# Swin attention of a ViT tower: both images in each 32-row quadrant, one normalisation per four tiles, one 128x128 output projection

## The chip, the cores and the metric

One Trainium2 chip, all 8 cores. Each core runs the same program on 2 of the 16 images, with no traffic between cores. The time is device microseconds of the slowest core, the median over runs. All data is float32.

## What is computed

The tower cuts each 224x224 image into 56x56 patches of 4x4, embeds them in 64 channels, runs two Swin blocks (window attention, then a feed-forward part), adds a class token, runs four layers of linear attention and a mixture of experts. The change touches only the window attention of the two Swin blocks and the weights that it reads:

```python
def _swin_block(x, p, shift, rpi, amask):
    ...
    xw = _window_partition(h)                      # windows of 7x7 = 49 tokens, 64 per image
    ...
    q, k, v = (qkv[0], qkv[1], qkv[2])             # 8 heads of 8 channels
    attn = jnp.einsum('bhnd,bhmd->bhnm', q * SCALE, k)
    attn = attn + p['rpb'][rpi].transpose(2, 0, 1)[None]
    ...
    attn = jax.nn.softmax(attn, axis=-1)
    o = jnp.einsum('bhnm,bhmd->bhnd', attn, v).transpose(0, 2, 1, 3).reshape(B_, N, C)
    o = o @ p['proj_w'].T + p['proj_b']
```

## The kernel before

The two images of a core lie in the two halves of the 128 partitions, channels by tokens. A tile of the attention is one window position, of both images at once; a block has NG = 64 tiles in 8 strips of 8. The order of each engine's work is written out by hand as a loop over slots i, in `swin_attention`, with semaphores between the engines. The work on one tile g is spread over the slots:

- slot g, PE: scores of all 8 heads of both images in one 128x128 product with 392 columns (L680). DVE adds the bias (L830) and takes the row maxima (L834); POOL subtracts them (L875).
- slot g+1, ACT: exponential (L763). POOL, two slots ahead, writes the next masked keys (L870).
- slot g+3, PE: four 128x128 transposes of the probabilities, two heads each (L688); ACT copies them out as `probT` (L776). In `probT` the 128 partitions are two heads x 64 keys, and the columns are image 0 (49 of 64), image 1.
- slot g+4, PE: values (L744) and sums (L749). For each of 4 head pairs j, the result lies in the 32 partitions of quadrant j of banks 6 and 7. `vb` holds for each image and head pair 32 stationary columns, of which 16 hold values and 16 are zero, so half the rows of a quadrant stay empty. Image 0 and image 1 lie beside each other in the columns. The sums, with 0/1 columns as the stationary operand, take both images in one product of 98 columns. A bank holds two tiles: 196 columns of values and 196 of sums.
- DVE, slot g+4 of every odd tile: reciprocal of the 196 columns of sums (L848), product with the 196 columns of values into `osb` (L853), for two tiles.
- every fourth slot: 8 small products with the window's tokens give the values of 4 tiles (L727), ACT copies them into `vb` (L786). Once per strip: queries (L697, ACT L795), keys (L701, ACT L804), and the output projection in slot 8s+14 (L719): two products of 64 stationary columns, one per image, each with 392 columns of `osb`, into the two halves of bank 0. ACT copies it out (L813) and POOL adds it to the residual stream (L882). The last strip's projection comes after the last tile, behind four variance products of the next layer norm (L708).

The projection's bias gets the value bias through a 1-column product (L669) ahead of the loop. The weights are folded once at the start by `fold_products` (PE) and `fold_stored` (ACT), between the products of the first layer norm.

Each float32 product shows in the trace as 2 weight loads and 2 matmuls, each transpose as 1 and 1.

## Time and profile before

| | us |
|---|---|
| median of 3 runs | 938.79 (938.26 to 939.06) |
| the profiled execution, its own time | 937.43 |
| span of its slowest core (core 6) | 935.4 |
| spans of its 8 cores | 930.4 to 935.4 |
| attention loop of block 1 (core 6), about | 55 to 200 |
| attention loop of block 2, about | 242 to 385 |

| engine | busy us | share of the span |
|---|---|---|
| PE | 871.4 | 93% |
| DVE | 612.9 | 66% |
| ACT | 602.0 | 64% |
| POOL | 387.0 | 41% |

PE is TensorE's matmuls and PEld its weight loads, DVE is VectorE, ACT ScalarE, POOL GpSimd. The profile is of one execution, on the slowest core. A share over the whole span mixes the stages; what counts for a change of the attention is what PE and DVE do inside the two loops. The ends of matmuls are modelled, so the distance between two starts tells more than a matmul's duration.

### The profile page before, as it was taken

The page shows a single profiled execution, that of the slowest core. Times are in us where ns is not written, and L with a number is a line of the kernel's source. Part 1 is how long each engine was busy: PE and PEld are TensorE (multiplying, and loading weights), DVE is VectorE, ACT ScalarE, POOL GpSimd, SP SyncE. Part 2 cuts the span into 40 slices and gives each one's busy share as a digit, 9 for nine tenths or more (in the row PEclk, how much of TensorE's full clock was granted, in tenths as well). Part 3 has the DMA queues.
Part 4 walks back from the last instruction along what each step waited for, and adds up shares of the span by engine and source line. Part 5 has one row for each costly group of instructions (what it writes and reads, how often), then busy time and mean ns, then how long its engine had stood idle before and what let it go on. Part 6 is the DMA issues. An engine that isn't in the chain of part 4 may idle for free.

```text
span 935.4 us, 20160 instructions; the slowest of 8 cores (930.4 to 935.4 us)
## 1 busy us (share of the span) xinstructions
PE 871.4 (93%) x7678; PEld 474.5 (51%) x7678; DVE 612.9 (66%) x1104; ACT 602.0 (64%) x1190; POOL 387.0 (41%) x464
## 2 busy tenths in 40 slices
PE   6989999999899999899899899999989988989995
PEld 3446666643466666444753574484467443333332
DVE  4458888964688889638573674666367455766563
ACT  2466766687666666775777667777666764446552
POOL 2078778720878888203430060051015001345453
PEclk9899999999999999999999999999999997999997
DMA  3150000000000000002000000000000000000000
GB/s 76 20 160 2 2 2 2 2 2 1 2 3 2 3 2 2 2 1 56 1 1 1 2 1 1 1 2 1 0 2 1 1 1 1 9 9 10 18 10 17
DMA packets 16980, 10.09 MB, mean 11 GB/s; under 512 B 14965, under 2 KB 15605, under 8 KB 16726
## 3 DMA queue, kind: packets, MB, share of 16 engines
q1 hardware_dynamic: 16494, 8.71, 3.8%
q8 instruction: 63, 1.03, 0.5%
q14 instruction: 31, 0.25, 0.1%
q10 hardware_dynamic: 392, 0.09, 0.0%
HBM read 7.04 MB, written 1.61 MB: 9 GB/s over the span
## 4 chain that ended last, share of the span: by engine, by line
PE 82%; DVE 6%; ACT 6%; issue 2%; POOL 2%; DMA 1%; SPq 0%; POOLq 0%; DVEq 0%; ACTq 0%
PE bank L680 10%; PE bank L230 8%; PE bank L388 8%; PE bank L378 7%; PE bank L1601 5%; PE bank L1582 5%; PE bank L688 5%; PE bank L744 4%; PE bank L1151 3%; PE bank L1162 2%; PE bank L1065 2%; PE bank L727 2%; PE bank L749 2%; PE bank L1140 2%; PE bank L1282 2%
## 5 line engine op out<-in xcount | busy, mean ns | idle before, releaser
L875 POOL TENSOR_TENSOR ssb<-ssb,smax 128x392 f32<-128x392 f32 x128 | 107.8, 843 | 53.8 <-DVE smax L834 53.8
L763 ACT ACTIVATE prob<-ssb 128x392 f32<-128x392 f32 x128 | 69.0, 539 | 92.6 <-POOL ssb L875 90.5
L680 PE MATMUL bank<-kbd,qbd 128*128 128x392 f32 x256 | 118.9, 549 | 3.1 <-issue 3.0
L870 POOL TENSOR_TENSOR kbd<-ksb,headmask 128x392 f32<-128x392 f32 x128 | 108.4, 848 | 0.9 <-ACT ksb L804 0.9
L249 ACT ACTIVATE rs<-bank,rows 128x396 f32<-128x396 f32 (+1 forms) x128 | 74.3, 591 | 53.5 <-PE bank L230 49.8
L230 PE MATMUL bank<-KS,spread 128*128 128x396 f32 (+1 forms) x240 | 100.6, 544 | 8.2 <-ACT KS L243 2.8
L1242 POOL TENSOR_TENSOR qs<-raw,qm 99x512 f32<-99x512 f32 x16 | 17.2, 1077 | 207.3 <-DVE qm L1212 207.3
L1630 ACT ACTIVATE hid<-bank,mv 128x396 f32<-128x396 f32 x128 | 68.6, 588 | 52.2 <-PE bank L1582 52.0
L848 DVE RECIPROCAL rcp<-bank 128x196 f32<-128x196 f32 x64 | 88.3, 1380 | 17.4 <-PE bank L749 16.8
L1678 POOL TENSOR_TENSOR pos<-pos 128x396 f32<-128x396 f32 x56 | 57.6, 1029 | 66.6 <-DVE pos L1664 66.3
L688 PEld LDWEIGHTS bank<-ident,prob 128*128 128x128 f32 x512 | 63.4, 141 | 40.9 <-issue 23.0
L406 ACT ACTIVATE hid<-bank,lv 128x396 f32<-128x396 f32 x128 | 64.7, 596 | 21.8 <-PE bank L378 21.8
L688 PE MATMUL bank<-ident,prob 128*128 128x128 f32 x512 | 77.2, 273 | 0.0
L776 ACT ACTIVATE probT<-bank 128x512 f32<-128x512 f32 x128 | 74.3, 582 | 2.3 <-PE bank L688 1.5
L834 DVE TENSOR_REDUCE smax<-ssb 128x8 f32<-128x392 f32 x128 | 71.8, 561 | 4.4
L230 PEld LDWEIGHTS bank<-KS,spread 128*128 128x128 f32 x240 | 44.3, 202 | 58.5 <-issue 17.1
L415 DVE SCALAR_TENSOR_TENSOR Y<-bank,lv,Y 128x396 f32<-128x396 f32 x32 | 20.2, 630 | 75.2 <-PE bank L388 75.2
L1582 PE MATMUL bank<-XN,w1f 64*128 64x396 f32 x256 | 63.1, 569 | 1.0 <-ACT hid L1630 1.0
L1601 PE MATMUL bank<-hid,mw 128*64 128x396 f32 x256 | 58.8, 539 | 0.0
L1659 DVE COPY pos<-bank 128x396 f32<-128x396 f32 x64 | 36.5, 570 | 31.2 <-PE bank L1595 31.1
L378 PE MATMUL bank<-XN,lw 64*128 64x396 f32 x256 | 53.1, 518 | 1.6 <-ACT hid L406 1.6
L1664 DVE SCALAR_TENSOR_TENSOR pos<-bank,mv,pos 128x396 f32<-128x396 f32 x64 | 40.3, 630 | 19.1 <-PE bank L1601 18.2
(224 smaller groups left out, 1723.8 us busy)
## 6 DMA issues: line engine op xcount, KB each, us to landing
lw<-in_lin_w SPq DMA_DIRECT2D x4, 512.0 KB, 10.2
pos<-in_positions SPq DMA_DIRECT2D x1, 1584.0 KB, 10.6
out<-raw SPq DMA_DIRECT2D x14, 99.0 KB
tw<-in_tok_w SPq DMA_DIRECT2D x2, 512.0 KB, 4.5
rel<-in_rpb_rev SPq DMA_DIRECT2D x49, 3.1 KB, 2.5
mw<-in_moe_w SPq DMA_DIRECT2D x1, 520.0 KB
w1f<-in_moe_w SPq DMA_DIRECT2D x1, 512.0 KB
KS<-in_patches SPq DMA_DIRECT2D x1, 392.0 KB, 5.5
```

The costliest lines, as they stand in the source:

```text
L230: pe.matmul(banks[var_banks[k % NV]][:, 0:width], spread[:, :], square_of(k), start=True, stop=True).then_inc(s_var, 1)
L249: act.activation(rs[:, (it * CH + k) % RS, 0:width], banks[var_banks[k % NV]][:, 0:width], ACT.Abs_reciprocal_sqrt, bias=eps).then_inc(s_r ...
L378: pe.matmul(up_bank(n)[:, 0:width], w1[h * C:(h + 1) * C, j * P:(j + 1) * P], XN[h * C:(h + 1) * C, k * width:(k + 1) * width], start=True ...
L388: last = pe.matmul(banks[4 + k % 2][h * C:(h + 1) * C, 0:width], w2[:, j * C:(j + 1) * C], hid[:, 4 * (k % 2) + 2 * j + h, 0:width], start ...
L680: pe.matmul(banks[1 + i % 2][:, 0:HEADS * WIN], qbd[:, (i // NW) % 2, i % NW, :], kbd[:, i % 4, :, :], start=True, stop=True).then_inc(sa[ ...
L688: last = pe.transpose(banks[3 + g % 2][:, j * P:(j + 1) * P], prob[:, g % 3, 2 * j:2 * j + 2, :], ident[:, :])
L776: act.activation(probT[:, g % 2, :, :].rearrange("p a b -> p (a b)"), banks[3 + g % 2][:, :], ACT.Copy).then_inc(sa["tev"], 1)
L848: dve.reciprocal(rcp[:, q % 2, :], o[:, 4 * WIN:8 * WIN]).then_inc(sa["rcp"], 1)
L870: pool.tensor_tensor(kbd[:, g % 4, :, :], k.unsqueeze(1).broadcast_to([P, HEADS, WIN]), headmask[:, :].unsqueeze(2).broadcast_to([P, HEADS ...
L875: pool.tensor_tensor(ssb[:, i % 3, :, :], ssb[:, i % 3, :, :], smax[:, i % 3, :].unsqueeze(2).broadcast_to([P, HEADS, WIN]), ALU.subtract) ...
L1582: pe.matmul(banks[UP[i % 4]][:, 0:CW], w1f[h * C:(h + 1) * C, e * P:(e + 1) * P], XN[h * C:(h + 1) * C, k * CW:(k + 1) * CW], start=True, ...
L1601: last = pe.matmul(banks[4 + m % 2][h * C:(h + 1) * C, 0:CW], mw[:, MW["w2"] + e * C:MW["w2"] + (e + 1) * C], hid[:, (g - 1 + h) % 8, :], ...
```

## The change

- The 32 stationary columns of a head pair are now different for the two images: image 0 has its 16 value columns in the first half, image 1 in the second (`HALF = 16`), zeros elsewhere. The products of the two images are added up in the same 32 rows and the same 49 columns: the first with `start`, the second on top of it. `vb` gets an offset of 16 columns for image 1.
- The sums go the same way, with two constants, one per image, so they take 8 products of 49 columns instead of 4 of 98.
- 196 columns of values and 196 of sums now hold four tiles, not two. Reciprocal and product on DVE, of the same size, come once per four tiles: 32 of each instead of 64. PE waits for them at every fourth tile only. The banks still alternate.
- `osb` has one plane, not two, and the projection is one product with 128 stationary columns, whose weights hold each image's rows in their place. The bias product is one too. The fold turns all 128 rows and 128 columns of the projection's weights.

```diff
-            osb = sbt("osb", [P, 2, 2, STRIP])
+            osb = sbt("osb", [P, 2, STRIP])
-            vb = sbt("vb", [P, 8, 2, HEADS // 2, QUAD])
+            vb = sbt("vb", [P, 8, VSTEP])
...
-                        fold_products(pe, n, tw[:, n, :], tw[0:C, n, TW["p"]:TW["p"] + P], C, tv[:, n, TV["p"]:TV["p"] + 2])
+                        fold_products(pe, n, tw[:, n, :], tw[:, n, TW["p"]:TW["p"] + P], P, tv[:, n, TV["p"]:TV["p"] + 2])
...
+                def values_of(g, h, j):
+                    return vb[:, g % 8, h * P + j * QUAD:h * P + (j + 1) * QUAD]
+
+                def ones_of(g, h, j):
+                    return sums[:, h, :]
...
-                            for h in range(2):
-                                last = pe.matmul(banks[0][h * C:(h + 1) * C, 0:STRIP], tw[:, it, TW["p"]:TW["p"] + C],
-                                                 osb[:, s % 2, h, :], start=True, stop=True)
-                            last.then_inc(sa["pj"], 1)
+                            pe.matmul(banks[0][:, 0:STRIP], tw[:, it, TW["p"]:TW["p"] + P],
+                                      osb[:, s % 2, :], start=True, stop=True).then_inc(sa["pj"], 1)
...
-                            if g >= 4 and g % 2 == 0:
-                                pe.wait_ge(sa["nrm"], at("nrm", NG // 2, g // 2 - 2))
-                            o = banks[6 + g // 2 % 2]
-                            for h in range(2):
-                                a = h * 2 * WIN + g % 2 * WIN
-                                for j in range(HEADS // 2):
-                                    pe.matmul(o[j * QUAD:(j + 1) * QUAD, a:a + WIN], vb[:, g % 8, h, j, :],
-                                              probT[:, g % 2, j, h * C:h * C + WIN], start=True, stop=True)
-                            d = o[:, 4 * WIN:8 * WIN].rearrange("p (h w n) -> p h w n", h=2, w=2)
-                            for j in range(HEADS // 2):
-                                pt = probT[:, g % 2, j, :].rearrange("p (h n) -> p h n", h=2)
-                                last = pe.matmul(d[j * QUAD:(j + 1) * QUAD, :, g % 2, :], sums[:, :], pt[:, :, 0:WIN],
-                                                 start=True, stop=True)
+                            if g >= 8 and g % 4 == 0:
+                                pe.wait_ge(sa["nrm"], at("nrm", NG // 4, g // 4 - 2))
+                            o = banks[6 + g // 4 % 2]
+                            for a, of_image in ((g % 4 * WIN, values_of), ((4 + g % 4) * WIN, ones_of)):
+                                for h in range(2):
+                                    for j in range(HEADS // 2):
+                                        last = pe.matmul(o[j * QUAD:(j + 1) * QUAD, a:a + WIN], of_image(g, h, j),
+                                                         probT[:, g % 2, j, h * C:h * C + WIN],
+                                                         start=(h == 0), stop=(h == 1))
                             last.then_inc(sa["av"], 1)
...
-                        if 0 <= g < NG and g % 2 == 1:
+                        if 0 <= g < NG and g % 4 == 3:
```

How it moves PE's instructions, first at the first projection of block 1 (slot 14); the names are those of the loop above, `bank0` is the projection's, 6 and 7 are those of values and sums. Before:

```order
L680 MATMUL bank1<-kbd,qbd 128x392 [waits att_add,att_kbd]
L688 MATMUL bank4<-ident,prob 128x128 [waits att_tev,att_exp]
L688 MATMUL bank4<-ident,prob 128x128 x3
L719 MATMUL bank0<-osb,tw 64x392 [waits att_kev,att_nrm]
L719 MATMUL bank0<-osb,tw 64x392
L744 MATMUL bank7<-probT,vb 32x49 [waits att_nrm,att_vev,att_tev]
L744 MATMUL bank7<-probT,vb 32x49 x7
L749 MATMUL bank7<-probT,sums 32x2x49 x4
```

And the same slot in the changed kernel:

```order
L687 MATMUL bank1<-kbd,qbd 128x392 [waits att_add,att_kbd]
L695 MATMUL bank4<-ident,prob 128x128 [waits att_tev,att_exp]
L695 MATMUL bank4<-ident,prob 128x128 x3
L725 MATMUL bank0<-osb,tw 128x392 [waits att_kev,att_nrm]
L749 MATMUL bank6<-probT,vb 32x49 [waits att_vev,att_tev]
L749 MATMUL bank6<-probT,vb 32x49 x7
L749 MATMUL bank6<-probT,sums 32x49 x8
```

The place of the projection is the same; it is one product, and four products of 98 columns have become eight of 49. Now DVE at the end of block 1, from slot 61 on. Before:

```order
L848 RECIPROCAL rcp<-bank6 128x196 [waits att_av]
L853 TENSOR_TENSOR osb<-bank6,rcp 128x2x98 [waits att_pj,att_rcp]
L830 SCALAR_TENSOR_TENSOR ssb<-bank1,rel 128x392 [waits att_exp,att_s]
L834 TENSOR_REDUCE smax<-ssb 128x8 [waits att_add]
L830 SCALAR_TENSOR_TENSOR ssb<-bank2,rel 128x392 [waits att_exp,att_s]
L834 TENSOR_REDUCE smax<-ssb 128x8 [waits att_add]
L848 RECIPROCAL rcp<-bank7 128x196 [waits att_av]
L853 TENSOR_TENSOR osb<-bank7,rcp 128x2x98 [waits att_rcp]
L842 TENSOR_TENSOR KS<-X 128x392 [waits att_residual_0] x2
L848 RECIPROCAL rcp<-bank6 128x196 [waits att_av]
L853 TENSOR_TENSOR osb<-bank6,rcp 128x2x98 [waits att_rcp]
L842 TENSOR_TENSOR KS<-X 128x392 [waits att_residual_0] x2
```

And in the changed kernel, the same four rows of scores and all that follows to the loop's end:

```order
L834 SCALAR_TENSOR_TENSOR ssb<-bank1,rel 128x392 [waits att_exp,att_s]
L838 TENSOR_REDUCE smax<-ssb 128x8 [waits att_add]
L834 SCALAR_TENSOR_TENSOR ssb<-bank2,rel 128x392 [waits att_exp,att_s]
L838 TENSOR_REDUCE smax<-ssb 128x8 [waits att_add]
L852 RECIPROCAL rcp<-bank6 128x196 [waits att_av]
L857 TENSOR_TENSOR osb<-bank6,rcp 128x196 [waits att_pj,att_rcp]
L846 TENSOR_TENSOR KS<-X 128x392 [waits att_residual_0] x4
L852 RECIPROCAL rcp<-bank7 128x196 [waits att_av]
L857 TENSOR_TENSOR osb<-bank7,rcp 128x196 [waits att_rcp]
```

The reciprocals of slots 61 and 65 are gone; those of slots 63 and 67 have stayed where they were, as has every second one through the loop (slots 7, 11, 15 and so on), while those of slots 5, 9, 13 and so on are gone.

## Rows read from the trace of the kernel before

**Rows 1.** The page: busy time, chain by engine; then spans of the cores.

```profile
PE 871.4 (93%) x7678; PEld 474.5 (51%) x7678; DVE 612.9 (66%) x1104; ACT 602.0 (64%) x1190; POOL 387.0 (41%) x464
...
PE 82%; DVE 6%; ACT 6%; issue 2%; POOL 2%; DMA 1%; SPq 0%; POOLq 0%; DVEq 0%; ACTq 0%
...
core 1: 930.4 us, clock 0.983
core 6: 935.4 us, clock 0.976
```

**Rows 2.** Busy time by stretch: length, then each engine's busy us, clock, DMA.

```profile
92.00:109.00 17.00, 17.00 (x276) 10.49 (x271) 14.76 (x24) 11.77 (x24) 13.43 (x17) 1.00 0.01 2
```

**Rows 3.** Groups by line and form, 50 to 390: busy us, mean ns, idle before.

```profile
L848 DVE RECIPROCAL rcp<-bank 128x196 f32<-128x196 f32 x64 | 88.3, 1380 | 17.4 <-PE bank L749 16.8
...
L853 DVE TENSOR_TENSOR osb<-bank,rcp 128x196 f32<-128x196 f32 x64 | 23.2, 362 | 2.2
```

**Rows 4.** Timeline of PE, slot 11 (keys): start, duration, line, count.

```profile
77.73 0.60 PE L688 MATMUL bank<-ident,prob 128*128 128x128 f32 x4
78.16 0.82 PE L701 MATMUL bank<-XN,tw 128*128 128x392 f32 x2
78.92 0.38 PE L744 MATMUL bank<-probT,vb 128*32 128x49 f32 x16
```

**Rows 5.** Timeline of PE, slot 14 (projection).

```profile
84.32 0.60 PE L688 MATMUL bank<-ident,prob 128*128 128x128 f32 x4
84.85 0.88 PE L719 MATMUL bank<-osb,tw 128*64 128x392 f32 x4
85.66 0.38 PE L744 MATMUL bank<-probT,vb 128*32 128x49 f32 x16
```

**Rows 6.** Timeline of PE, narrow windows in one tile: duration grows with the count.

```profile
181.51 0.93 PE L680 MATMUL bank<-kbd,qbd 128*128 128x392 f32 x2
...
182.80 0.25 PE L744 MATMUL bank<-probT,vb 128*32 128x49 f32 x4
...
182.80 0.38 PE L744 MATMUL bank<-probT,vb 128*32 128x49 f32 x16
183.00 0.27 PE L749 MATMUL bank<-probT,sums 128*32 128x98 f32 x4
...
183.00 0.35 PE L749 MATMUL bank<-probT,sums 128*32 128x98 f32 x8
183.28 0.93 PE L680 MATMUL bank<-kbd,qbd 128*128 128x392 f32 x2
```

**Rows 7.** Chain of waits around slots 5 to 8 of block 1.

```profile
66.80 1.39 DVE rcp L848
...
69.72 0.85 POOL ssb L875
...
71.04 0.58 ACT probT L776
```

**Rows 8.** Timeline of PEld: weight loads that waited for ACT, and one that didn't.

```profile
69.72 0.24 PEld L744 LDWEIGHTS bank<-probT,vb 128*32 128x32 f32 x16 [0.17 <-issue]
...
71.67 0.24 PEld L744 LDWEIGHTS bank<-probT,vb 128*32 128x32 f32 x16 [0.34 <-ACT probT L776]
...
184.75 0.24 PEld L744 LDWEIGHTS bank<-probT,vb 128*32 128x32 f32 x16 [0.34 <-ACT probT L776]
```

**Rows 9.** Timeline of block 2's end: POOL's residual part between two subtractions.

```profile
376.68 1.28 POOL L882 TENSOR_TENSOR X<-X,psb 128x343 f32<-128x343 f32 x3
...
376.96 0.56 DVE L834 TENSOR_REDUCE smax<-ssb 128x8 f32<-128x392 f32 x1
...
377.92 0.84 POOL L875 TENSOR_TENSOR ssb<-ssb,smax 128x392 f32<-128x392 f32 x1
```

**Rows 10.** Timeline of PE at block 1's end: variance products, then the last projection.

```profile
199.08 0.49 PE L708 MATMUL bank<-KS,spread 128*128 128x392 f32 x1
199.50 0.88 PE L719 MATMUL bank<-osb,tw 128*64 128x392 f32 x4
```

More of the change, by code:

```diff
@@ L46 @@
 QUAD = 32
+HALF = QUAD // 2
 NW = GRID // WS
@@ L130, in vit_tower @@
         headmask = sb("headmask", [P, HEADS])
-        sums = sb("sums", [P, QUAD])
+        sums = sb("sums", [P, 2, QUAD])
         lw = sb("lw", [P, LAYERS, LW_N])
@@ L424, in vit_tower @@
         block = ctx.enter_context(nc.Block())
+        VSTEP = 2 * (P + HALF)
         with ExitStack() as tok:
@@ L468, in _ @@
                     sp.dma_start(headmask[:, :], t["headmask"]).then_inc(s_id, 16)
-                    sp.dma_start(sums[:, :], t["sums"]).then_inc(s_id, 16)
+                    sp.dma_start(sums[:, :, :], t["sums"]).then_inc(s_id, 16)
                     load_swin(1)
@@ L553, in _ @@
                 def _(pool):
-                    for m in (qbd[:, :, :, :], prob[:, :, :, :], vb[:, :, :, :, :]):
+                    for m in (qbd[:, :, :, :], prob[:, :, :, :], vb[:, :, :]):
                         pool.memset(m, 0.0).then_inc(s_tc, 1)
@@ L583, in stored_fold @@
                     if i in (6, 8):
-                        fold_stored(act, (i - 6) // 2, tw[:, (i - 6) // 2, :], C)
+                        fold_stored(act, (i - 6) // 2, tw[:, (i - 6) // 2, :], P)
                 def split_fold(dve, k):
@@ L667, in _ @@
                             pe.wait_ge(s_rs, (norms + 1) * CH)
-                            for h in range(2):
-                                last = pe.matmul(banks[6][h * C:(h + 1) * C, 0:1], tw[:, it, TW["p"]:TW["p"] + C],
-                                                 tv[:, it, TV["v"]:TV["v"] + 1], start=True, stop=True)
-                            last.then_inc(sa["pb"], 1)
+                            pe.matmul(banks[6][:, 0:1], tw[:, it, TW["p"]:TW["p"] + P],
+                                      tv[:, it, TV["v"]:TV["v"] + 1], start=True, stop=True).then_inc(sa["pb"], 1)
                         if 0 <= i < NG:
@@ L783, in _ @@
                             for e in range(2):
-                                o = vb[e * C:(e + 1) * C, 4 * (n % 2):4 * (n % 2) + 4, :, :, e * HD:(e + 1) * HD]
-                                v = banks[5][e * C:(e + 1) * C, 0:4 * C].rearrange("p (x d) -> p x d", d=HD)
-                                last = act.activation(o.rearrange("p w i j d -> p (w i j) d"), v, ACT.Copy)
+                                o = vb[e * C:(e + 1) * C, 4 * (n % 2):4 * (n % 2) + 4, :]\
+                                    .rearrange("p w (i x) -> p (w i) x", i=2)[:, :, 0:P]\
+                                    .rearrange("p w (j c) -> p w j c", c=QUAD)[:, :, :, e * HD:(e + 1) * HD]
+                                v = banks[5][e * C:(e + 1) * C, 0:4 * C]\
+                                    .rearrange("p (w j d) -> p w j d", j=HEADS // 2, d=HD)
+                                last = act.activation(o, v, ACT.Copy)
                             last.then_inc(sa["vev"], 1)
@@ L1734, in diagonal, with by_quadrant @@
     return o
-def by_quadrant(a):
+def by_quadrant(a, image):
     o = np.zeros((HEADS // 2, QUAD, a.shape[1]), a.dtype)
-    o[:, :2 * HD] = a.reshape(HEADS // 2, 2 * HD, a.shape[1])
+    o[:, image * HALF:(image + 1) * HALF] = a.reshape(HEADS // 2, HALF, a.shape[1])
     return o.reshape(P, a.shape[1])
@@ L1763, in constants @@
     c["headmask"] = twice(np.kron(np.eye(HEADS, dtype=np.float32), np.ones((HD, 1), np.float32)))
-    sums = np.ones((2, C, QUAD), np.float32)
-    sums[0, :, HD:2 * HD] = 0.0
-    sums[1, :, 0:HD] = 0.0
-    c["sums"] = sums.reshape(P, QUAD)
+    sums = np.zeros((2, C, 2, QUAD), np.float32)
+    for e in range(2):
+        for image in range(2):
+            a = image * HALF + e * HD
+            sums[e, :, image, a:a + HD] = 1.0
+    c["sums"] = sums.reshape(P, 2, QUAD)
     region = np.zeros((2, WS), np.int32)
@@ L1815, in laid_out @@
         w.append(np.concatenate([diagonal(qkv[:, :C]), diagonal(qkv[:, C:2 * C]), *by_head,
-                                 twice(g("w1")[l].T), twice(by_quadrant(g("proj_w")[l].T).T), twice(g("w2")[l])], axis=1))
+                                 twice(g("w1")[l].T), np.concatenate([by_quadrant(g("proj_w")[l].T, image).T for image in range(2)], axis=0), twice(g("w2")[l])], axis=1))
         b = g("qkv_b")[l]
@@ L1819, in laid_out @@
         v.append(np.concatenate([both(g("n1g")[l]), spread_out(g("n1b")[l]), both(g("n2g")[l]), spread_out(g("n2b")[l]),
-                                 both(g("proj_b")[l], g("b2")[l], b[:C], b[C:2 * C]), by_quadrant(b[2 * C:, None]),
+                                 both(g("proj_b")[l], g("b2")[l], b[:C], b[C:2 * C]), by_quadrant(b[2 * C:, None], 0) + by_quadrant(b[2 * C:, None], 1),
                                  f1.reshape(2, P).T], axis=1))
```

15 lines of the change are left out of this document (6 added, 9 removed).

## The prediction, made before the changed kernel ran

> **What bounds the kernel now.** I read the page first: PE is busy for 93% of the span and holds 82% of the chain that ended last; DVE holds 6% [rows 1]. That is an average, so I then took busy time by stretch inside the attention loop: in 17 us in the middle of block 1, PE is busy for all 17.00, DVE for 14.76, POOL for 13.43, at the full granted clock [rows 2]. So inside the loops PE has no gaps to fill, and DVE, though at 87%, runs in its shadow. What the change takes from DVE is worth something only where PE waits for DVE's work. What it does to PE's own stream counts in full. That splits the work into four: PE's projection, PE's values and sums, PE's few waits, and the ends of the loops.
>
> **The projection.** It falls from two products with 64 stationary columns to one with 128. By counting, half of it is gone. The timeline says otherwise. From the transposes (start 84.32) to the values (start 85.66) the projection's slot takes 1.34 us [rows 5]. The keys' product has the form that the projection will have (128 stationary columns, 392 moving), stands between the same neighbours, and takes 78.92 - 77.73 = 1.19 us [rows 4]. So the two 64-wide halves already run side by side in the array, and what goes is 0.15 us, not half. There are 7 in the stream of each block: 14 x 0.15 = 2.1 us. The last of each block follows the variance products: it starts 0.42 us after the last of them [rows 10], where like products follow each other at about 0.33 (the keys' two matmuls last 0.82 together, one lasts 0.49, as the one in rows 10 does); so 0.09 us of start goes and 0.88 - 0.82 = 0.06 of length [rows 4, 10], again 0.15. It stands on the chain, since ACT copies it before it takes up the next norm: 0.3 us for two. Together **-2.4 us**. Lower bound of the gain: nothing, if the step from 64 to 32 stationary columns was cheaper than that from 128 to 32 will be; upper: 2.7.
>
> **Values and sums on PE.** 16 matmuls of 49 columns and 8 of 98 become 32 of 49: 784 + 784 columns become 1568, the same. The question is whether short ones are paid by their columns. Narrow windows show it: matmuls go in sets of four, one per quadrant. From 4 to 16 of the 49-column ones the duration grows from 0.25 to 0.38, 0.043 us a set; one set more of 98 columns adds 0.35 - 0.27 = 0.08 [rows 6]. Before: 2 x 0.08 = 0.16 for the sums; after 4 x 0.043 = 0.17. With rounding a tile costs between nothing and 0.013 us more, times 128 tiles: 0 to 1.7 us. Since 98 columns at the pace of 49 would be 0.087, nearer to equal, I take 0.005: **+0.6 us**. The second image's product adds to what the first has just written; but the two matmuls of every float32 product do the same already, the second onto the first, at full pace. Issue: a tile gets 16 more PE records in the same 1.77 us (183.28 - 181.51, the scores of two tiles in a row, a plain slot). Those of one tile already start in sets of four within 0.2 us [rows 6], so I cost it at nothing.
> The Trainium skill (TensorEngine Tiling (Array Packing), Instruction Overhead) says the opposite for short moving operands: a matmul carries about 60 cycles, so that one column takes as long as 60. By that rule, as an estimate, 16 x 60 = 960 cycles would stand in place of 8 x 98 = 784, and four side by side at 2.4 GHz would make +18 ns a tile, +2.3 us in all. The rows above show 49 columns at half the price of 98, with no such floor.
>
> **What DVE gives up.** 32 of 64 reciprocals at 1.38 and 32 of 64 products at 0.36 [rows 3]: 32 x 1.74 = 56 us of DVE. PE does not see them, with two exceptions. First, in slots 5 and 57 a reciprocal (66.80, 1.39 us) holds up the next scores on DVE, these the subtraction on POOL (69.72), this the exponential on ACT, and ACT works in order, so the copy of an older tile's probabilities (71.04) comes late [rows 7]. PE's load for the values then sat idle for 0.34 us where it usually sits for 0.17, which is the change of tile form [rows 8]. There are four such places, two per block (the rows show block 1's). Slots 5 and 57 are just the ones whose reciprocals go; those that stay, in slots 7, 11 and so on to 59, cause no wait today, because a slot with a query, key or projection product lies behind them. 4 x 0.17 = **-0.7 us** (0 to -0.7). Second, at the end of block 2 the reciprocal of slot 61 delays POOL's subtraction for tile 62, and with it the residual part (376.68 to 377.96). That one then holds up the last subtraction (377.92), whose maxima were ready at 376.96 + 0.56 = 377.52 [rows 9]. With the reciprocal gone this chain is 0.4 us shorter, and the last score product is next. I take **-0.3 us** (0 to -0.4). In block 1 the residual part is one instruction, and I take nothing. The last reciprocal stays, but the one of slot 65 ahead of it goes; next in line there is PE with its eight variance matmuls, so nothing more.
> No new wait: PE now waits for DVE at every fourth tile, for a group that ended four tiles before; the projection of slot 8s+14 needs the product of slot 8s+11, as before.
>
> **At nothing.** The `vb` copies on ACT keep size and count; another step between columns should not matter, and ACT has over 5 us of 17 free [rows 2]. The bias product lies ahead of the loop, where PE waits for the first keys. The fold gains 64 columns in two products and two copies. At 0.33 us for 392 columns one matmul gets 0.05 longer, about 0.2 us over both folds, beside the first norm; the same weights then need no half-height product. From -0.2 to +0.3, taken as 0.
>
> **Sum.** -2.4 + 0.6 - 0.7 - 0.3 = -2.8 us. On the profiled execution's own time, 937.4, that is 934.6. That execution was 1.4 below the median of the runs shown, so on the median I put 938.8 - 2.8 = **936.0 us**. With the terms' bounds the likeliest case reaches from 935.0 to 936.9.
>
> **Rivals.**
> - *The gain is given back in the stream.* The projection saves less than 0.15 because the change of form comes back elsewhere in the slot, or the sums cost their upper bound: 938.8 - 2.8 + 1.7 = 937.7, or without the projection's term 938.4. For it: the projection's 0.15 is read from a neighbour, not from itself. Against: same neighbours, same form. Within 0.2% of before.
> - *Slower: the second image waits for the first.* If adding onto the same columns makes PE wait until the first image's set has come out, each tile pays twice. The price is what follows the last sums set now: from 183.00 to 183.28, less two sets of 0.08, 0.12 us [rows 6]. 128 x 2 x 0.12 = 31 us, 967. It decides from 0.037 us a tile on (2.8 + 1.9 over 128). Against: float32 products add onto themselves at full pace. A weaker form is that of short matmuls that are not paid by columns: a 49-column set of sums at the 0.08 of a 98-column one makes 2 x 0.08 x 128 = 20 us, 956. Rows 6 speak against it, but only for values, not for sums; the rule named above would be a part of it.
> - *More than I count.* If the relieved DVE and POOL also shorten the first slots, where the chain goes through reciprocal, scores and subtraction [rows 7], a microsecond per block might go: 934.0.
> - *The clock decides.* Cores run the same program in 930.4 (mean clock 0.983) to 935.4 us (0.976) [rows 1]. The time is that of the slowest. A shift of 3 us in where the clock falls on it can cover the whole effect: 936.0 give or take 1.5.
>
> **Chances.** My forecast 0.58; given back or covered by the clock, 936.9 to 940.7, 0.26; more than counted 0.08; slower 0.08 (0.04 for the wait between images, 0.02 for unpaid short matmuls, 0.02 for the clock). A measurement of this kernel can tell about 0.2%, 1.9 us, from no change; my forecast lies just beyond that. So faster 0.65, same 0.27, slower 0.08. For 8 in 10 the range goes from 934.4 (part of the larger gain) to 938.6 (most of what is given back).
>
> **What would show it.** In the profile after: the projection's slot should take 1.19 us from transposes to values, not 1.34 (otherwise the first term is wrong). A plain slot should stay at 1.77 to 1.78 (over 1.80: the second term). The values' loads should not wait 0.34 us for ACT in slots 8 and 60. In block 2 the last subtraction should follow its maxima directly. DVE's busy time should fall from 613 to about 557 us with PE's nearly unchanged, which is the point: 56 us off an engine that is not the bound, for some 1 us.

## The result, and the profile after

The changed kernel takes 933.36 us, the median of runs from 932.07 to 934.07. The kernel before took 938.92 beside it. The ratio is 0.9941, 95% interval 0.9922 to 0.9961: faster by 5.5 us, where I had forecast 2.8. The time lies just below my range. In some executions the cores of one die run at a lower granted clock and take longer: ratios and averages over executions leave these out, medians do not, and where the two differ I go by the ratio. The profiled execution took 932.07 us. Its page, then the spans of its cores, against [rows 1]:

```profile
span 930.1 us, 22072 instructions; the slowest of 8 cores (925.1 to 930.1 us)
PE 865.7 (93%) x8666; PEld 485.7 (52%) x8666; DVE 561.3 (60%) x1040; ACT 603.5 (65%) x1190; POOL 388.3 (42%) x464
...
core 3: 930.1 us, clock 0.980
...
core 5: 925.1 us, clock 0.986
```

On the slowest core of each, DVE's busy time fell by 52 us, PE's by 6. To see where the time went, I took the start of the same instruction on all 8 cores of both traces and averaged, since each core's clock falls at other places:

| from, to | before, us | after, us | difference |
|---|---|---|---|
| start, first query product of block 1 | 50.2 | 46.9 | -3.3 |
| to the scores of the third tile | 9.4 | 8.5 | -0.9 |
| to the last projection of block 1 | 140.5 | 139.3 | -1.2 |
| to the scores of the third tile of block 2 | 45.1 | 45.2 | +0.1 |
| to the last projection of block 2 | 141.0 | 139.3 | -1.7 |
| to the end | 546.6 | 549.1 | +2.5 |
| all | 932.8 | 928.3 | -4.5 |

The two attention loops give -2.9, the size that I had counted. The surprise is the first two lines, -4.2 together. The change touches little ahead of the first query product: one product in each of the two folds, its copy, and what is loaded and cleared.

**The start.** Busy time by stretch on core 6, in columns: us, busy PE, PEld, DVE, ACT, POOL with their counts, the granted clock of PE, DMA share and GB/s. Before:

```profile
core 6 of [0, 1, 2, 3, 4, 5, 6, 7], span 935.4 us
...
26.00:32.00 6.00, 4.59 (x18) 2.54 (x18) 1.76 (x5) 2.40 (x6) 0.00 (x0) 0.92 0.10 5
32.00:38.00 6.00, 6.00 (x13) 3.61 (x13) 1.49 (x5) 1.01 (x2) 0.00 (x0) 0.51 0.11 6
```

After:

```profile
core 6 of [0, 1, 2, 3, 4, 5, 6, 7], span 929.1 us
...
26.00:32.00 6.00, 4.54 (x20) 2.84 (x20) 1.76 (x5) 2.45 (x6) 0.00 (x0) 1.00 0.10 5
32.00:38.00 6.00, 6.00 (x20) 3.48 (x19) 3.96 (x10) 3.57 (x8) 0.00 (x0) 1.00 0.10 6
```

PE is busy for all of 32 to 38 us in both, but before it does so at about half the clock (0.51, the 1.2 GHz level), with 13 matmuls where after there are 20 at 2.4 GHz. A busy PE is not a fast PE, and PE's busy share of 93% cannot show this. Every core of the kernel before has such a stretch between 30 and 40 us, 3.4 or 6.8 us long; no core of the changed one has. A second such stretch lies in the table's next row, behind 50 us: cores of before spend 4.3 us on average at half clock there, cores of after 1.7. The timeline of PE over both folds says which product differs. Before, core 6:

```profile
24.64 0.43 PE L321 MATMUL bank<-turn,tw 64*128 64x64 f32 x2
25.00 0.70 PE L324 MATMUL bank<-tw,fold 128*128 128x256 f32 x2
...
29.44 0.91 PE L320 MATMUL bank<-tw,fold 128*128 128x384 f32 x2 [1.41 <-ACT tw L335]
...
32.89 1.65 PE L569 MATMUL bank<-XN,pe_a 128*128 128x392 f32 x2
```

After, core 6:

```profile
24.67 0.39 PE L322 MATMUL bank<-turn,tw 128*128 128x128 f32 x2
24.90 0.60 PE L325 MATMUL bank<-tw,fold 128*128 128x256 f32 x2
...
29.28 0.91 PE L321 MATMUL bank<-tw,fold 128*128 128x384 f32 x2 [1.46 <-ACT tw L336]
...
31.61 0.91 PE L572 MATMUL bank<-XN,pe_a 128*128 128x392 f32 x2
```

The wait of PE behind the first fold is almost the same in both, 1.41 and 1.46 us. After it, L569 takes 1.65 us for two matmuls before, and L572 0.91 after. The fold product itself, with twice the rows and twice the columns, is even shorter: 0.23 us to the next start in place of 0.36. The half-height one costs more than its columns. The Trainium skill (TensorEngine Tiling (Array Packing), Key Properties) says that changing the tiling mode drains TensorE. The trace agrees with it: the product of another tile form than its neighbours takes 0.13 us more.

**The loops.** Timeline of PE after, core 3, around a projection in block 1, against [rows 5], then the end of the block, against [rows 10]:

```profile
79.03 0.93 PE L687 MATMUL bank<-kbd,qbd 128*128 128x392 f32 x2
79.79 0.60 PE L695 MATMUL bank<-ident,prob 128*128 128x128 f32 x4
80.23 0.82 PE L725 MATMUL bank<-osb,tw 128*128 128x392 f32 x2
80.98 0.38 PE L749 MATMUL bank<-probT,vb 128*32 128x49 f32 x16
...
81.47 0.93 PE L687 MATMUL bank<-kbd,qbd 128*128 128x392 f32 x2
...
83.24 0.93 PE L687 MATMUL bank<-kbd,qbd 128*128 128x392 f32 x2
...
193.90 0.82 PE L725 MATMUL bank<-osb,tw 128*128 128x392 f32 x2
```

From the transposes (79.79) to the values (80.98) the projection's slot takes 1.19 us, as forecast; [rows 5] had 1.34. The plain slot is 83.24 - 81.47 = 1.77 us. Averaged over a block it went from 1.772 to 1.777. The slots with a projection went from 2.581 to 2.438.

The two slots per block in which PE waited 0.34 us for ACT [rows 8] are plain ones now. PEld after, core 3, where [rows 8] has its last row:

```profile
177.61 0.24 PEld L749 LDWEIGHTS bank<-probT,vb 128*32 128x32 f32 x16 [0.17 <-issue]
179.38 0.24 PEld L749 LDWEIGHTS bank<-probT,vb 128*32 128x32 f32 x16 [0.17 <-issue]
```

And the end of block 2, against [rows 9]. Timeline of all engines, core 3:

```profile
369.49 1.29 POOL L884 TENSOR_TENSOR X<-X,psb 128x343 f32<-128x343 f32 x3 [0.25 <-ACT psb L817]
...
370.20 0.56 DVE L838 TENSOR_REDUCE smax<-ssb 128x8 f32<-128x392 f32 x1
...
370.84 0.84 POOL L877 TENSOR_TENSOR ssb<-ssb,smax 128x392 f32<-128x392 f32 x1
```

The subtraction starts 0.08 us after its maxima are ready (370.76); before it was 0.40. The residual part ends at 370.78, so it is next in line, level with the maxima.

DVE by line, core 3, against [rows 3]:

```profile
L852 DVE RECIPROCAL rcp<-bank 128x196 f32<-128x196 f32 x32 | 44.1, 1377 | 7.2 <-PE bank L749 7.2
...
L857 DVE TENSOR_TENSOR osb<-bank,rcp 128x196 f32<-128x196 f32 x32 | 11.6, 362 | 1.1
```

### The profile page after: what moved, and what is told of

Read it like the earlier page. It is cut to its first block, busy times and chain, and to the rows that moved or that the text cites. A ratio compares the mean times of both kernels' runs of the same rounds, so it can differ in the third digit from the quotient of the medians.

```text
span 930.1 us, 22072 instructions; the slowest of 8 cores (925.1 to 930.1 us)
## 1 busy us (share of the span) xinstructions
PE 865.7 (93%) x8666; PEld 485.7 (52%) x8666; DVE 561.3 (60%) x1040; ACT 603.5 (65%) x1190; POOL 388.3 (42%) x464
## 4 chain that ended last, share of the span: by engine, by line
PE 84%; ACT 6%; DVE 5%; issue 2%; POOL 2%; POOLq 0%; DVEq 0%; ACTq 0%
PE bank L687 12%; PE bank L231 8%; PE bank L389 8%; PE bank L379 7%; PE bank L749 7%; PE bank L695 6%; PE bank L1603 5%; PE bank L1584 5%; PE bank L1153 3%; PE bank L1164 3%; PE bank L1067 2%; PE bank L732 2%; PE bank L1142 2%; PE bank L1284 2%; ACT KS L1074 2%
## 5 line engine op out<-in xcount | busy, mean ns | idle before, releaser
L834 DVE SCALAR_TENSOR_TENSOR ssb<-bank,rel 128x392 f32<-128x392 f32 x64 | 36.0, 562 | 39.8 <-PE bank L687 39.8
L834 DVE SCALAR_TENSOR_TENSOR ssb<-bank,bias 128x392 f32<-128x392 f32 x64 | 35.9, 562 | 39.7 <-PE bank L687 39.7
```

The lines of the kernel that those rows point to most:

```text
L834: dve.scalar_tensor_tensor(sv.rearrange("p h m -> p (h m)"), banks[1 + i % 2][:, 0:HEADS * WIN], QSCALE, window, ALU.mult, ALU.add)\
```

## The experiments

The question was whether the 3 to 4 us at the start came with the fold product, through the clock, or had another cause, and whether the counted terms hold one by one. Every ratio is against runs of the kernel before on the same chip.

**1. The fold as before, in the changed kernel.**

```diff
-                        fold_products(pe, n, tw[:, n, :], tw[:, n, TW["p"]:TW["p"] + P], P, ...)
+                        fold_products(pe, n, tw[:, n, :], tw[0:C, n, TW["p"]:TW["p"] + P], C, ...)
...
-                        fold_stored(act, (i - 6) // 2, tw[:, (i - 6) // 2, :], P)
+                        fold_stored(act, (i - 6) // 2, tw[:, (i - 6) // 2, :], C)
```

> The changed kernel with the fold of the projection's weights as it was before: a product of 64 rows by 128 stationary columns with 64 moving columns, and 64 columns stored. The second 64 weight columns stay unfolded, so the output is not the reference's; every instruction after the fold has the size it has in the changed kernel. Theory A (the 2.7 us that the forecast missed come from TensorE's clock at the start: before, all eight cores stand at half the granted clock at about 31 to 38 us, after the change none does, because the fold's product now fills the array): the drop at about 31 us comes back on most cores, the first score product of the third tile comes about 4 us later than in the changed kernel, and the time is about 936, 2.5 to 3 us above it. Theory B (the clock at the start fell as it did by the phase of that one execution or through something else in the change, DVE's relief or the smaller program): no drop at 31 us, time within 1 us of the changed kernel's 933.4.

Measured: 937.65 us, ratio 0.9981 (0.9971 to 0.9990). Most of the gain is gone. The stretch at half clock between 30 and 40 us is back on 6 of 8 cores. The loops stay as short as in the changed kernel (plain slots 1.777 us, slots with a projection 2.437). Busy time by stretch, core 6:

```profile
26.00:32.00 6.00, 4.58 (x17) 2.46 (x16) 1.76 (x5) 2.40 (x6) 0.00 (x0) 0.91 0.10 5
32.00:38.00 6.00, 6.00 (x13) 3.54 (x13) 1.48 (x5) 1.01 (x2) 0.00 (x0) 0.52 0.10 5
```

**2. The wide fold alone, in the kernel before.**

```diff
-                        fold_products(pe, n, tw[:, n, :], tw[0:C, n, TW["p"]:TW["p"] + P], C, ...)
+                        fold_products(pe, n, tw[:, n, :], tw[:, n, TW["p"]:TW["p"] + P], P, ...)
```

> The kernel before with one edit: the fold's product for the projection takes all 128 rows and gives 128 columns, of which the first 64 are stored as before, so what is computed stays the same. Theory A: the clock drop at about 31 us goes on all cores and the time falls by 2.5 to 3 us to about 936, with the attention loops as long as before (projection slot 2.58 us, plain slot 1.77 us). Theory B: the drop stays and the time is that of the kernel before, 938.8 within 0.5.

Measured: 934.71, ratio 0.9949 (0.9936 to 0.9961), with nothing of the attention changed. No core has a stretch at half clock before 50 us, and the scores of the third tile start at 55.4 us (59.6 before, 55.4 after). The loops take what they took: 140.5 and 140.9. Core 6:

```profile
26.00:32.00 6.00, 4.59 (x20) 2.74 (x20) 1.76 (x5) 2.40 (x6) 0.00 (x0) 1.00 0.10 5
32.00:38.00 6.00, 6.00 (x20) 3.50 (x19) 4.35 (x11) 3.91 (x9) 0.00 (x0) 1.00 0.10 6
```

So the smallest edit of the change, which I had costed at nothing, brings 4.8 us when made alone (0.0051 of 939.8). With experiment 1 there are now all four combinations, as ratios to the kernel before:

| | fold of 64 rows, 64 columns | fold of 128 rows, 128 columns |
|---|---|---|
| attention as before | 1 | 0.9949 |
| attention changed | 0.9981 | 0.9941 |

Read along the rows, the fold brings 4.8 or 3.8 us. Read down the columns, all the other edits together bring 1.8 or 0.8 us (each ratio has an interval of 1 to 2 us to either side), though they take 2.9 us off the loops. The next section comes back to that.

**3. Rows or columns of the fold product?** Two more kernels, each with one half of the fold's edit undone. 128 rows with 64 moving columns:

```diff
-                        fold_products(pe, n, tw[:, n, :], tw[:, n, TW["p"]:TW["p"] + P], P, ...)
+                        fold_products(pe, n, tw[:, n, :], tw[:, n, TW["p"]:TW["p"] + P], C, ...)
...
-                        fold_stored(act, (i - 6) // 2, tw[:, (i - 6) // 2, :], P)
+                        fold_stored(act, (i - 6) // 2, tw[:, (i - 6) // 2, :], C)
```

> The changed kernel, with the fold product of the projection weights over all 128 rows, but of 64 moving columns, and a copy of 64: the other half of the projection's weights stays unfolded, which changes the output and no other instruction. Theory A, what keeps the clock up at 31 us is the longer stream (64 columns more in each of the two float32 passes): the half-clock stretch at 31 to 39 us comes back on most cores, as with the fold product of before (937.65 us there), 936 to 938. Theory B, it is the full height of the operand (128 rows in place of 64): no stretch at 31 us, and the time of the changed kernel, 933.3. The sum of counted terms has no difference between the two: 933.3 as well.

64 rows with 128 moving columns:

```diff
-                        fold_products(pe, n, tw[:, n, :], tw[:, n, TW["p"]:TW["p"] + P], P, ...)
+                        fold_products(pe, n, tw[:, n, :], tw[0:C, n, TW["p"]:TW["p"] + P], P, ...)
```

> The counterpart: 128 moving columns as in the changed kernel, but only 64 rows of weights, so that the second 64 weight columns come out as zero (the output is changed, no other instruction is). Theory A (length of the stream): no half clock at 31 us, 933.3. Theory B (height): half clock at 31 to 39 us on most cores, 936 to 938.

Measured: 934.57, ratio 0.9950 (0.9935 to 0.9965), for the full height; 938.16, ratio 0.9996 (0.9987 to 1.0006), for the half height. Theory A, the length of the stream, falls. With everything of the change in place but 64 rows in this one product, the whole gain is gone. Cores with a half clock before 45 us in the profiled execution:

| fold product, rows x moving columns | kernels profiled | cores with the stretch |
|---|---|---|
| 64 x 64 (before) | 1 | 8 of 8 |
| 64 x 64 (in the changed kernel) | 1 | 6 of 8 |
| 64 x 128 | 1 | 4 of 8 |
| 128 x 64 | 1 | 1 of 8 |
| 128 x 128 | 10 | 0 of 80 |

The stretch comes on some cores and not on others, and the largest difference goes with the height; one core of eight is too few to say what the columns do. A product of 64 rows is also one of another tile form than its neighbours, so these runs do not tell its height from the change of form, and why the clock falls behind it stays open. A mere shift in time does not bring the stretch back: in the two kernels of experiment 5, below, the folds start 0.5 us later, and none of their 16 cores has it. Timeline of PE in the half-height kernel, core 1:

```profile
30.61 0.48 PE L322 MATMUL bank<-turn,tw 64*128 64x128 f32 x2
31.02 0.76 PE L325 MATMUL bank<-tw,fold 128*128 128x256 f32 x2
```

It takes 0.41 us to the next start, for the same 128 columns that take 0.23 at full height.

**4. The projection as two products of 64 stationary columns again.**

```diff
-                            pe.matmul(banks[0][:, 0:STRIP], tw[:, it, TW["p"]:TW["p"] + P],
-                                      osb[:, s % 2, :], start=True, stop=True).then_inc(sa["pj"], 1)
+                            for h in range(2):
+                                last = pe.matmul(banks[0][h * C:(h + 1) * C, 0:STRIP],
+                                                 tw[:, it, TW["p"] + h * C:TW["p"] + (h + 1) * C],
+                                                 osb[:, s % 2, :], start=True, stop=True)
+                            last.then_inc(sa["pj"], 1)
```

> The changed kernel with the output projection done as two products of 64 stationary columns, into the two halves of the bank, as before; the same result. The forecast's first term says that the projection's slot goes from 2.44 back to 2.58 us and the time rises by 16 x 0.15 = 2.4 us, to about 935.8. The rival, that the change of tile form comes back elsewhere or that the start of the loop sets the gain: less than 1 us.

Measured: 935.75, ratio 0.9955 (0.9941 to 0.9968). Core 3, timeline of PE:

```profile
79.77 0.60 PE L695 MATMUL bank<-ident,prob 128*128 128x128 f32 x4
80.30 0.88 PE L726 MATMUL bank<-osb,tw 128*64 128x392 f32 x4
81.11 0.38 PE L752 MATMUL bank<-probT,vb 128*32 128x49 f32 x16
```

The 1.34 us are back; on average a projection's slot takes 2.586 in place of 2.438. 14 x 0.148 = 2.1 in the stream, and 2.0 us at the mean end, the average of the 8 cores' spans (930.3 against 928.3). The first term holds as a length of the stream. In the metric it is less sharp: by the ratios (0.9955 against 0.9940) undoing it costs 1.4 us, and over all executions the mean end is 930.4 against 928.6 to 929.0.

**5. DVE's work given back, first form.** Idle reciprocals and products in SBUF, one of each for every group of four tiles. The first kernel had the product over 196 columns, the second over 98:

```diff
+                        if 0 <= g < NG and g % 4 == 1:
+                            dve.wait_ge(sa["av"], at("av", NG, g))
+                            dve.reciprocal(idle[:, 0, :], idle[:, 1, :])
+                            dve.tensor_tensor(idle[:, 2, 0:98], idle[:, 1, 0:98], idle[:, 1, 0:98], ALU.mult)
```

> The changed kernel, with the 32 reciprocals and 32 products that DVE lost put back as idle work of the same size on a buffer of its own, at the places where they stood (every tile that leaves 1 over 4, behind the same wait for PE), so 56 us more DVE work. The forecast's third term says +0.7 us for the four waits of 0.17 and up to +0.3 at the end of block 2: 934.4. The rival that DVE's relief brought the 2.7 us that were missed says +3 us or more: 936.5.

> As after_dve_load, but with an idle product of half the columns: the one of the run before took 0.615 us where the kernel's own takes 0.362, which was 8 us of DVE too much and made two waits a strip that the kernel before does not have. With the load as it was (1.38 + 0.36) the third term of the forecast says: slots 8 and 60 of each block 0.17 us longer, no others, up to 0.3 at the end of block 2, in all +0.7 to +1.0 us against the changed kernel. The rival (DVE's relief is worth the missing 2.7 us) says +3 or more; it would show as waits in many slots.

Measured: 937.1, ratio 0.9964 (0.9951 to 0.9978), and 937.96, ratio 0.9980 (0.9968 to 0.9992), some 3 us more than I expected. Neither is a clean undoing. Groups of DVE in the second:

```profile
L854 DVE RECIPROCAL idle<-idle 128x196 f32<-128x196 f32 x32 | 44.1, 1378 | 16.1 <-PE bank L751 15.8
L855 DVE TENSOR_TENSOR idle<-idle 128x98 f32<-128x98 f32 x32 | 16.5, 514 | 0.0
```

The product reads both operands from SBUF, and its mean of 0.51 us hides a wide spread, 0.20 to 0.85, where the real one, out of a bank, takes 0.36 with twice the columns. The timeline of core 3 shows what goes with it, first a short one, then a long one:

```profile
72.07 0.85 POOL L880 TENSOR_TENSOR kbd<-ksb,headmask 128x392 f32<-128x392 f32 x1
72.74 0.30 DVE L855 TENSOR_TENSOR idle<-idle 128x98 f32<-128x98 f32 x1
...
81.00 0.85 POOL L880 TENSOR_TENSOR kbd<-ksb,headmask 128x392 f32<-128x392 f32 x1
81.12 0.84 DVE L855 TENSOR_TENSOR idle<-idle 128x98 f32<-128x98 f32 x1
```

Both end 0.11 to 0.12 us after the product on POOL that was under way when they began (72.92 and 81.85). The 16 of 256 that met no work on POOL took 0.20 us each. So my idle product was not too wide: it waited for POOL's to end, which the product out of a bank does not (0.36 to 0.37 us in all 240 cases of experiment 6, 208 of them beside work on POOL). Clearing the idle buffer also makes the start 0.5 us later (the first fold at 24.1, not 23.6 us). And one plain slot of most strips of block 2 grew from 1.78 to 2.14. These runs show how near DVE is to the bound in block 2: a product that comes up to 0.5 us late, and a plain slot waits 0.36. They don't measure my third term.

**6. DVE's work given back, as it was.** The idle reciprocal and product take the bank of the group before, so that form and source are those of the real ones, and nothing is added at the start:

```diff
+                        if 4 <= g < NG and g % 4 == 1:
+                            dve.wait_ge(sa["av"], at("av", NG, g))
+                            o = banks[6 + (g // 4 - 1) % 2]
+                            dve.reciprocal(idle[:, 0, :], o[:, 4 * WIN:8 * WIN]).then_inc(sa["idr"], 1)
+                            dve.wait_ge(sa["idr"], at("idr", NG // 4 - 1, g // 4 - 1))
+                            dve.tensor_tensor(idle[:, 1, :], o[:, 0:4 * WIN], idle[:, 0, :], ALU.mult).then_inc(sa["idl"], 1)
```

> The changed kernel with DVE's removed work given back in the form that it had: at every tile 4q + 1 (q from 1) one more reciprocal of 196 columns out of the bank of the group before, and the product out of the same bank, into a buffer nobody reads; 15 of each per block in place of 16, 52 us of DVE in all, and nothing at the start of the program. PE waits for this product, of three tiles earlier, instead of the real one. My terms (the 0.17 us stalls in slots 8 and 60 of each block, 0.7, and the end of block 2, 0.3) give 933.3 + 1.0 = 934.3, with plain slots at 1.777. Rival from the earlier run with the idle work in SBUF (937.96, one slot per strip longer by 0.07 us in block 1 and 0.36 in block 2): the relief of DVE was worth 3 us in the loops and something else gave as much back: 936 to 937.

Measured: 934.56 us, ratio 0.9944 (0.9925 to 0.9962). With all 52 us of DVE given back the metric hardly moves against 0.9941. The trace shows my places. Groups of DVE, then PEld around slot 60 of block 1, core 3:

```profile
L852 DVE RECIPROCAL idle<-bank 128x196 f32<-128x196 f32 x30 | 41.5, 1383 | 13.7 <-PE bank L750 13.1
...
L854 DVE TENSOR_TENSOR idle<-bank,idle 128x196 f32<-128x196 f32 x30 | 10.8, 361 | 1.0
```

```profile
178.67 0.24 PEld L750 LDWEIGHTS bank<-probT,vb 128*32 128x32 f32 x16 [0.17 <-issue]
...
180.61 0.24 PEld L750 LDWEIGHTS bank<-probT,vb 128*32 128x32 f32 x16 [0.33 <-ACT probT L778]
```

That is the wait of [rows 8], back in its slot, once per block. The one in slot 8 is not, since the idle work begins a group later. From the last scores to the last projection, block 1 takes 9.4 us (9.1 in the changed kernel) and block 2 takes 9.7 (9.1). From the third tile to the last projection the loops are 0.3 and 0.8 us longer than in the changed kernel, 1.1 in all, where my terms had 1.0. The mean end of the profiled execution does not show it (928.4 against 928.3).

**7. The change again, and throwaway products in PE's waits.** If the clock is what moved, keeping PE busy in its waits, so that the clock stays up, should pay as well. Three versions of the changed kernel get products whose result nobody reads: 7 in a wait of 5 us ahead of the experts; then also 2 before the first scores of each block; then also 2 and 3 in the last layer norm.

```diff
                         if turning(i) is not None:
+                            if i == LAG:
+                                for _ in range(7):
+                                    pe.matmul(banks[2][:, 0:CW], turn[:, :], XN[:, 0:CW], start=True, stop=True)
...
+                            for _ in range(2):
+                                pe.matmul(banks[2][:, 0:STRIP], turn[:, :], XN[:, 0:STRIP], start=True, stop=True)
...
+                if k in (0, 4):
+                    for _ in range(2 + k // 4):
+                        pe.matmul(banks[2 if k == 0 else 6][:, 0:STRIP], turn[:, :], rel[:, 0, :], start=True, stop=True)
```

> The changed kernel unchanged, beside the kernel before on this chip, for the others to be compared with. All: -5 to -6 us against before; no stretch at half clock at 31 us on any core; clock low at about 52, 236 or 425 us on some cores, and for 13 to 24 us in all between 762 and 796 on every core.

> The changed kernel with 7 products into a free bank, thrown away, put on PE ahead of its longest wait (5 us at 769 to 774, for the expert weights from DVE), so that PE is busy there. Theory A, that the clock's falls after such gaps are what moves the time beyond the counted terms: less half clock between 762 and 796 than the 13 to 24 us of the changed kernel, and 3 to 6 us faster than it, about 929. Rival: the clock falls all the same, or what follows waits for ACT and DVE rather than PE: within 1 us of the changed kernel, or slower by the 0.5 us by which the products run over.

> As after_warm_experts, and also 2 such products ahead of the first scores of each Swin block, where PE waits 1.5 us. Theory A: the half clock at 52 and 236 us goes as well, another 1 to 2 us. Rival: the first scores start 0.3 to 0.6 us later per block for nothing.

> The version with throwaway products in PE's waits (before the first scores of each block and in the 5 us wait at 769 us), plus 2 and 3 throwaway products of 392 columns in the two waits of 1.1 us in the last layer norm (at 753 and 757 us on the cores with the longest span). Theory: the cores that set the time lose 3 to 5 us to a half clock at 762 us that begins before the 5 us wait; held up earlier, they lose none there, and the slowest span falls from 929.9 to about 926.5: 928.5 us. Rival: the products stand in the way of the next variance product (0.33 us each at worst, 5 of them 1.6 us), and the clock falls at another place: 931.5 to 933.

| kernel | median, us | ratio (95%) | spans of the cores | half clock at 740 to 805, mean us |
|---|---|---|---|---|
| the change again | 933.29 | 0.9940 (0.9928 to 0.9952) | 924.9 to 931.1 | 17.1 |
| + 7 products | 933.39 | 0.9936 (0.9923 to 0.9949) | 923.7 to 931.3 | 7.7 |
| + 2 per block | 931.88 | 0.9922 (0.9909 to 0.9935) | 921.7 to 929.9 | 7.7 |
| + 5 in the norm | 930.84 | 0.9897 (0.9876 to 0.9919) | 921.5 to 925.1 | 4.7 |

The first version moved the mean end of the profiled execution from 928.7 to 926.5 and left the metric, where I had expected 929: its two slowest cores still spend 13.7 us at half clock there. The second has no half clock at 52 and 236 us on any core. The third leaves 3.4 us of it on the two cores that set the time, and none more than 6.8. Spans by core of the third, where core 3 had 929.8 us and core 5 929.9 in the second:

```profile
core 3: 923.7 us, clock 0.991
...
core 5: 921.9 us, clock 0.992
core 6: 925.1 us, clock 0.989
```

The last version is 1% faster than the kernel before, and beats the changed one as well, by 4 us by the ratios. Its mean end is at 923.3 us. The ratio makes 929.7 us, where I had expected 928.5.

## Why the prediction was right or wrong

It was wrong in size: -5.5 in place of -2.8. Three steps failed, and the clock is in all of them. The loops gave 2.9 us, the size forecast for the whole, but in the metric the counted edits bring only 0.8 to 1.8 us and the fold 3.8 to 4.8.

**"At nothing": the fold, "From -0.2 to +0.3, taken as 0".** This is the step that failed first of all. I costed the fold product by its columns and its neighbours' durations and did not ask what clock it and what follows ran at. Experiments 1 and 2 show it from both sides: the edit alone is worth 4.8 us, and without it most of the gain goes. The rows for it were in the trace of before: granted clock 0.92 and then 0.51 in the twelve microseconds behind the first fold. I had looked at the clock inside the loop [rows 2], and as a mean by core [rows 1], but not at the stretch around an edit. On average over the cores the stretch lasts 6.0 us (6.8 on six, 3.4 on two), worth up to 3.0 us of PE's work, and the two fold products are 0.13 us shorter each; the start shows -3.3. Behind it, the 2.6 us less at half clock after 50 us are worth up to 1.3; the table's row to the third tile shows -0.9.

**"The clock decides": 936.0 give or take 1.5.** The rival named the mechanism but gave it no place and no direction, and drew its size from the spread between cores. The change held the clock up on all 8 cores at once, and for that the spread is no bound.

**The projection, -2.4.** Right in the loops. The slot is 0.143 us shorter (0.15 forecast), 14 times 2.0, and undoing it costs 2.1 in the stream. The last one of each block now starts 0.33 us after the variance product ahead of it and lasts 0.82, before 0.42 and 0.88, as forecast. By counting, half of the product goes; what went is a ninth of the 1.34 us that its part of the slot took.

**Values and sums, +0.6.** Right, within a bound of 0 to 1.7 out of which 0.6 was a choice: plain slots +0.005 us a tile, 0.6 over 128. 32 matmuls of 49 columns cost nearly what 16 of them and 8 of 98 did. The second image doesn't wait for the first, so the slower rival falls with its 967 and 956. The prediction's estimate from cycles, +18 ns a tile, did not come, but it was worked out wrongly. A matmul of 392 columns takes 0.33 us at the 2.4 GHz level [rows 4, 10], which is two cycles a column, and so one of 49 takes about 100 cycles (0.043 us a set [rows 6]) and not 49. The Trainium skill (TensorEngine Tiling (Array Packing), Instruction Overhead) puts the overhead of a matmul at about 60 cycles, so that one column takes as long as 60. The matmuls compared here are all longer than that, so they do not test it.

**DVE's waits, -0.7, and the end of block 2, -0.3.** Right as places: the four waits are gone, experiment 6 brings back the one it can in each block, and the last subtraction follows its maxima. From the last scores to the last projection block 2 lost 0.5 us (9.6 to 9.1), of which 0.15 is the projection; block 1 lost 0.2. DVE's busy time fell to 561, not 557, though the two groups gave up their 56 us as counted [rows 3] and the other groups changed by 0.5 us in all. The busy time counts overlapping instructions once, and the next add on DVE begins before the product has ended (on core 6 of before at 85.39 us, where the product runs from 85.11 for 0.36). The overlaps of these adds were 8.6 us in all and are 5.0, since half the products are gone. As a size of the metric this term is too small for experiment 6 to resolve.

**Sum of the loops.** -1.2 and -1.7 from the third tile to the last projection, where my terms make -1.2 and -1.5 (7 x 0.15 + 0.09 of the projection, 2 x 0.17 of waits, +0.3 of values and sums, and in block 2 the 0.3 of its end). The error is in the start (-4.2 to the third tile) and in the rest (+2.5).

**"What it does to PE's own stream counts in full".** This step failed too: of the 2.9 us that the loops gained, the metric shows 1.8 with the old fold and 0.8 with the wide one. I followed the same instructions of ACT in both traces, averaged over the cores. The changed kernel is 7.0 us ahead from the end of block 2 to 424 us, 6.3 at 445, 5.8 at 770, 4.9 at 815 and 4.5 at the end. The first and the third of these losses lie where its clock is lower. Between 424 and 445 us cores of before spend 0.9 us on average at half clock (2 of 8 cores have such a stretch), those of after 3.0 (7 of 8). Between 770 and 815 us (times of before), in the last layer norm and the first experts, it is 13.4 and 16.1 us. At half speed 2.1 and 2.7 us more cost up to 1.1 and 1.4; the lead fell by 0.7 and 0.9. Another 0.35 us go at about 476 us on every core without any half clock; their cause is open. Windows of core 6 at the same times, before, then after, where the changed kernel is some 7 us further in the work (granted clock 0.75 and 0.68):

```profile
765.00:785.00 20.00, 14.41 (x56) 7.80 (x55) 12.02 (x32) 9.91 (x19) 0.00 (x0) 0.75 0.00 0
```

```profile
765.00:785.00 20.00, 14.06 (x48) 4.82 (x46) 11.86 (x31) 9.83 (x19) 1.73 (x2) 0.68 0.00 0
```

No instruction of these stages was changed. That the clock falls otherwise there because everything ahead ended earlier is an argument from the traces; no run here moved these stages alone in time. The 4.5 us are those of one pair of executions: over all executions the mean end of before is 933.9 to 934.4 us, by chip, and that of the changed kernel 928.6 and 929.0 in its two sets, so the lead at the end is nearer 5.4.

**The range.** "From 935.0" is narrower than the bounds of its own terms, which together allow -2.7 + 0 - 0.7 - 0.4 - 0.2 = -4.0 us, 934.8. The 933.36 measured lies beyond that as well.

## What to carry to other kernels

Before costing an edit at nothing, read the granted clock in the stretch around it and in the one behind it, not only in the loop that the change is about; a busy PE at half clock looks full. Where the clock is down on all cores next to a product that the change touches, price the whole stretch as a possible gain (and the reverse as a loss). Do not take a gain in a loop as a gain at the end where later stages have stretches at half clock: make each part of the change alone and compare. Throwaway full-array products in PE's waits are worth a trial, and are to be judged by the slowest core's span, since a gain on the other cores does not show in the metric.

## What the runs showed that I had not expected

- One small product, made twice, decides some 5 us of 938: with 64 rows instead of 128 the ratio to the kernel before is 0.9996, with 128 it is 0.9940.
- A half-height product costs more than its columns between full-height neighbours: 0.36 us for 64 columns and 0.41 for 128, against 0.23 for 128 at full height.
- On DVE a product of two SBUF operands of 98 columns took 0.20 us with POOL idle and up to 0.85 beside a product on POOL, ending 0.11 to 0.12 us after it. One of 196 columns with an operand in a bank took 0.36 us beside POOL and without it.
- Edits that took 2.9 us off the two loops brought 0.8 to 1.8 us in the metric.
- In the 5 us wait ahead of the experts 7 throwaway products cost nothing in the metric and took the mean half clock there from 17.1 to 7.7 us.
